# Key maxima of three cross attentions: two 64-row tiles side by side, two query tiles to an entry

**Profiler page.** The page is one execution under the profiler, slowest core; times in us unless marked ns, Lnnn a source line. Parts: engine busy times, 40 slices in busy tenths (PEclk is TensorE's granted clock), DMA queues, the critical chain, the costliest instruction groups (busy, mean ns, idle before and its releaser), DMA issues. The chain is left out here.

```text
span 2559.3 us, 43085 instructions
## 1 busy us (share of the span) xinstructions
PE 2271.8 (89%) x15574; PEld 1523.7 (60%) x15574; DVE 1581.3 (62%) x3722; ACT 1213.0 (47%) x2038; POOL 694.7 (27%) x868
## 2 busy tenths in 40 slices
PE   3789899998999999949999998799998798699995
PEld 2678644444445799924444443467665445589995
DVE  6635377884564221268999955666566555767775
ACT  7552246665342111126777774522443334257764
POOL 7010322321201033241111002000356310348861
PEclk8789978998998999957999999789999898699998
DMA  7000222220203299742131101031111210689995
GB/s 249 17 1 1 49 48 42 46 40 21 35 26 122 90 333 332 279 113 39 27 51 27 27 7 47 2 116 38 32 27 19 58 19 6 218 286 382 378 355 202
DMA packets 86519, 268.97 MB, mean 105 GB/s; under 512 B 25354, under 2 KB 43906, under 8 KB 70300
## 3 DMA queue, kind: packets, MB, share of 16 engines
q1 hardware_dynamic: 70628, 233.10, 29.3%
q0 software_dynamic: 15680, 33.12, 4.0%
HBM read 207.36 MB, written 23.94 MB: 90 GB/s over the span
## 5 line engine op out<-in xcount | busy, mean ns | idle before, releaser
L1678 ACT ACTIVATE prob<-st_ps 128x1024 f32<-128x1024 f32 x448 | 412.8, 934 | 157.4 <-PE st_ps L1539 155.7
L1698 DVE TENSOR_REDUCE cmax<-ring 128x1 f32<-128x512 f32 x640 | 400.2, 683 | 43.2 <-PE ring L1547 42.0
L3148 PE MATMUL A<-xbT,w 128*128 128x128 f32 x2512 | 302.4, 276 | 4.8 <-DMA w<-L3f_W_dram 2.4
L3148 PEld LDWEIGHTS A<-xbT,w 128*128 128x128 f32 x2512 | 291.2, 193 | 7.8 <-issue 3.9
L1586 PE MATMUL acc<-prob,v 128*32 128x256 f32 (+2 forms) x3200 | 262.8, 402 | 5.0 <-DVE byq L1730 4.1
L1539 PE MATMUL st_ps<-qst,kst 64*128 64x512 f32 (+3 forms) x560 | 135.6, 483 | 6.5 <-DMA qst<-parts 3.9
L1694 DVE CUSTOM_DVE_ANT_0 masked<-ring,causal_wide 128x512 bf16<-128x512 f32 (+3 forms) x256 | 113.3, 486 | 42.2 <-PE ring L1547 41.2
L1547 PE MATMUL ring<-kst,qst 48*128 48x512 f32 (+3 forms) x560 | 132.9, 401 | 3.7 <-DVE cmax L1694 1.8
L3052 POOL DMA_INDIRECT xT<-x_rows_dram,src x79 | 115.0, 1456 | 53.1 <-DVE src L3386 29.3
L1586 PEld LDWEIGHTS acc<-prob,v 128*32 128x32 f32 x3200 | 64.6, 109 | 108.2 <-issue 91.8
L3441 DVE TENSOR_TENSOR plain<-parts,A 128x512 f32<-128x512 f32 x39 | 26.9, 689 | 156.0 <-ACT parts L3261 156.0
(11 more groups left out here) (500 smaller groups left out, 5025.2 us busy)
## 6 DMA issues: line engine op xcount, KB each, us to landing
w<-L3f_W_dram SPq DMA_DIRECT2D x79, 1026.0 KB
w<-L1f_W_dram SPq DMA_DIRECT2D x39, 1536.0 KB
room<-y_rows_dram SPq DMA_DIRECT2D x8, 1024.0 KB, 10.6
kst<-parts SPq DMA_DIRECT2D x120, 64.0 KB, 2.4
qst<-parts SPq DMA_DIRECT2D x120, 64.0 KB, 2.4
gate<-L2f_gates_dram SPq DMA_DIRECT2D x5, 1536.0 KB, 7.2
first<-parts SPq DMA_DIRECT2D x96, 64.0 KB, 2.4
qT<-dense SPq DMA_DIRECT2D x84, 64.0 KB, 2.4
```

Of the source, the lines that this page charges most:

```text
L1678: act.activation(prob[:, step % PROBS, 2 * p:2 * p + 2, 0:n], st_ps[:, p, :, 0:n], ACT.Exp, scale=scale)\
L1698: dve.tensor_reduce(cmax[:, a, t:t + 1, k0 // CH], spot(key)[:, 0:k1 - k0], AX.X, ALU.max)\
L3148: mm = pe.matmul(A[:, j % 2 * 2 + a, f * TB:(f + 1) * TB], up_w(w[:, j % WB], a, k, f), xbT[:, j % 2, k, :], start=(k == 0), stop=(k == KT ...
```

**Starting point.**

| what | before |
|---|---|
| median time of three executions | 2561.57 us (2561.27 to 2561.71) |
| span of the profiled execution | 2559.3 us |
| TensorE matmuls, busy | 2271.8 us (89%) |
| TensorE weight loads, busy | 1523.7 us (60%) |
| VectorE, busy | 1581.3 us (62%) |
| maxima matmuls, line 2410 | 320 records (two per tile), 109.5 us busy, 441 ns each |
| maxima on VectorE, line 2537 | 160, 76.0 us busy, 478 ns each |
| layers' maxima matmuls, first and last start | 651.5 and 2119.4 us |

**Task.**

```python
q = _split_heads(query @ Wq.T)      # 16 heads of 16
k = _split_heads(key @ Wk.T)
v = _split_heads(value @ Wv.T)
scores = jnp.einsum('bhqd,bhkd->bhqk', q, k) * SCALE
scores = jnp.where(mask == 0, NEG, scores)
probs = jax.nn.softmax(scores, axis=-1)
attn = jnp.einsum('bhqk,bhkd->bhqd', probs, v)
return attn.transpose(0, 2, 1, 3).reshape(b, s, d) @ Wo.T
```

**Patch.** Each query tile's maxima come from two matmuls with 64 partitions each (two heads, 154 columns), the first into one bank and the second into the next. An entry is now two query tiles over both banks, with the mask added by two matmuls for both tiles (in layer 1 only for the first tile), and one VectorE maximum over 4 x 2 x 77 elements. The first entries of the lead-in also use the four banks of `st_ps`; from the tenth entry on all use the two banks of `max_ps`. In a step one entry stands ahead of the weighing and one behind it, on TensorE and VectorE alike.

```diff
--- before.py
+++ after.py
@@ -2276,7 +2276,9 @@
     NX = H // G // HU
     VW = 2 * HD
     TL = S // P
-    PER = TL + 1
+    ENT = TL // 2
+    PER = ENT + 1
+    EARLY = (0, 1, 2, 0, 2, 1, 0, 1, 2)
     LEAD = 2
     HALVES = S // CH
     units = [(b, u) for b in range(NB) for u in range(NX)]
@@ -2321,9 +2323,21 @@
             acc = psum(nc, inner, "acc", [P, CH])
             block = inner.enter_context(nc.Block())
 
-            def heads(ap):
-
-                return ap.rearrange("p (a m) -> p a m", a=HU)
+            def banks(e):
+
+                if e < len(EARLY) and EARLY[e] < 2:
+                    return st_ps[:, 2 * EARLY[e]:2 * EARLY[e] + 2, :]
+                return max_ps[:, :, :]
+
+            def four(e):
+
+                return banks(e).rearrange("p r (a c) -> p (r a) c", a=2)[:, :, 0:2 * M].rearrange("p a (t m) -> p a t m", t=2)
+
+            def read_before(e):
+
+                if e >= len(EARLY):
+                    return e
+                return max([i + 1 for i in range(e) if EARLY[i] == EARLY[e]], default=0)
 
             def placed_in(g):
 
@@ -2395,35 +2409,46 @@
                                        start=(k == 0), stop=(k == KT - 1))
                     mm.then_inc(s.q_ready, 1)
 
-                def piece(g, t):
+                def pieces(g, i):
                     b, u = units[g]
-                    e = g * PER + t
-                    if e >= 2:
-                        pe.wait_ge(s.max_done, e - 1)
+                    e = g * PER + i
+                    if read_before(e):
+                        pe.wait_ge(s.max_done, read_before(e))
+                    elif EARLY[e] < 2:
+                        pe.wait_ge(s.k_kept, min(NX, 2 * EARLY[e] + 2))
                     else:
                         pe.wait_ge(s.v_kept, 1)
-                    if t == 0:
+                    if i == 0:
                         pe.wait_ge(*placed_in(g))
                         pe.wait_ge(s.kbd_done, u * NB + b + 1)
-                    masked = kind != "xcausal" or t == 0
-                    to = max_ps[:, e % 2, 0:HU * M]
-                    mm = pe.matmul(to, qT[:, g % SLOTS, t * P:(t + 1) * P], kbd[:, u, b].rearrange("p a m -> p (a m)"),
-                                   start=True, stop=(not masked), skip_group_check=True)
-                    if masked:
-                        rows = env.causal_qk[:, 0:M] if kind == "xcausal" else mask.qk(b, t)
-                        mm = pe.matmul(heads(to), env.identb[:, :], over(rows, HU), start=False, stop=True, skip_group_check=True)
+                    to = four(e)
+                    for t in range(2):
+                        masked = kind != "xcausal" or (i == 0 and t == 0)
+                        for r in range(2):
+                            rows = slice(64 * r, 64 * (r + 1))
+                            mm = pe.matmul(to[:, 2 * r:2 * r + 2, t, :], qT[rows, g % SLOTS, (2 * i + t) * P:(2 * i + t + 1) * P],
+                                           kbd[rows, u, b, 2 * r:2 * r + 2, :], start=True, stop=(not masked), skip_group_check=True)
+                    for r in range(2 if kind != "xcausal" or i == 0 else 0):
+                        if kind == "xcausal":
+                            mm = pe.matmul(to[:, 2 * r:2 * r + 2, 0, :], env.identb[:, :], over(env.causal_qk[:, 0:M], 2),
+                                           start=False, stop=True, skip_group_check=True)
+                        else:
+                            mm = pe.matmul(to[:, 2 * r:2 * r + 2], env.identb[:, :], mask.qk(b, 2 * i).unsqueeze(1).broadcast_to([P, 2, 2, M]),
+                                           start=False, stop=True, skip_group_check=True)
                     mm.then_inc(s.max_ready, 1)
 
                 def turn(g):
-                    e = g * PER + TL
+                    e = g * PER + ENT
                     pe.wait_ge(s.max_done, e)
-                    pe.transpose(max_ps[0:HU * TL, e % 2, 0:P], negc[:, g % 2].rearrange("p a t -> p (a t)"), env.ident[:, :])\
+                    pe.transpose(max_ps[0:HU * TL, 0, 0:P], negc[:, g % 2].rearrange("p a t -> p (a t)"), env.ident[:, :])\
                       .then_inc(s.max_ready, 1)
 
                 def scores(g, h):
                     b, u = units[g]
                     hc = g * HALVES + h
                     masked = (kind == "xcausal" and h == 0) or kind == "xmask"
+                    if hc == 0:
+                        pe.wait_ge(s.max_done, len(EARLY) - 1)
                     for a in range(HU):
                         rows = slice(32 * a, 32 * (a + 1))
                         if hc and a % 2 == 0:
@@ -2462,11 +2487,11 @@
                 values()
                 for h in range(HALVES):
                     query(1, h)
-                for t in range(TL):
-                    piece(0, t)
+                for i in range(ENT):
+                    pieces(0, i)
                 turn(0)
-                for t in range(TL):
-                    piece(1, t)
+                for i in range(ENT):
+                    pieces(1, i)
                 pe.wait_ge(s.k_kept, NX)
                 pe.wait_ge(s.ones_ready, 2)
                 for hc in range(N * HALVES + 1):
@@ -2480,11 +2505,12 @@
                         if h == 0 and g + 1 < N:
                             turn(g + 1)
                     for gg in range(G):
-                        for t in range(4 * h + gg * 4 // G, 4 * h + (gg + 1) * 4 // G):
-                            if g + LEAD < N:
-                                piece(g + LEAD, t)
+                        if g + LEAD < N:
+                            pieces(g + LEAD, 2 * h + gg)
                         if hc:
                             weigh(*divmod(hc - 1, HALVES), gg)
+                    if G == 1 and g + LEAD < N:
+                        pieces(g + LEAD, 2 * h + 1)
 
             @block.scalar
             def _(act):
@@ -2531,18 +2557,17 @@
 
             @block.vector
             def _(dve):
-                def piece(g, t):
-                    e = g * PER + t
+                def pieces(g, i):
+                    e = g * PER + i
                     dve.wait_ge(s.max_ready, e + 1)
-                    dve.tensor_reduce(negc[:, g % 2, :, t], heads(max_ps[:, e % 2, 0:HU * M]), AX.X, ALU.max, negate=True)\
-                       .then_inc(s.max_done, 1)
+                    dve.tensor_reduce(negc[:, g % 2, :, 2 * i:2 * i + 2], four(e), AX.X, ALU.max, negate=True).then_inc(s.max_done, 1)
 
                 def turn(g):
-                    e = g * PER + TL
+                    e = g * PER + ENT
                     dve.wait_ge(s.max_ready, e + 1)
                     if g:
                         dve.wait_ge(s.c_loaded, 16 * HU * g)
-                    dve.tensor_copy(crow[:, :], max_ps[0:HU * TL, e % 2, 0:P]).then_inc(s.max_done, 1)
+                    dve.tensor_copy(crow[:, :], max_ps[0:HU * TL, 0, 0:P]).then_inc(s.max_done, 1)
 
                 def evacuate(g, h, gg):
                     b, u = units[g]
@@ -3571,7 +3597,7 @@
             with nc.cleanup_on_exit(), ExitStack() as right:
                 front = first_routed(right)
                 stacked_attention(nc, env, group("L2a_"), "full", float(D ** -0.5), 112, front, ahead=cross_weights("L2x_", wx))
-            mask = named(qk=staticmethod(lambda b, t: env.pad_qk[:, b, :]), kq=staticmethod(lambda b: env.pad_kq[:, b, :]))
+            mask = named(qk=staticmethod(lambda b, t: over(env.pad_qk[:, b, :], 2)), kq=staticmethod(lambda b: env.pad_kq[:, b, :]))
             right = ExitStack()
             with ExitStack() as ws:
                 split = expert_split(nc, ws, group("L2f_"), 3, 3, 128)
@@ -3609,7 +3635,7 @@
 
                 self_attention(nc, env, group("L3a_"), "window", float(HD ** -0.5), 176, front, masks=masks)
                 right.close()
-                mask = named(qk=staticmethod(lambda b, t: seen_qk[:, b, t, :]), kq=staticmethod(lambda b, lo, hi: seen_kq[:, b, lo:hi]))
+                mask = named(qk=staticmethod(lambda b, t: seen_qk[:, b, t:t + 2, :]), kq=staticmethod(lambda b, lo, hi: seen_kq[:, b, lo:hi]))
                 cross_attention(nc, env, group("L3x_"), "xmask", HD, float(HD ** -0.5), wx[:, :], 192, mask,
                                 route=named(Wr=d["L3f_Wr"], E=16, b=d["L3f_router_b"]))
```

**Outcome.** Faster: a run takes 0.55% less time than it did.

The changed kernel takes 2542.8 us (median of seven executions), the kernel before 2560.69 us (seven too, the three known before among them). The ratio on record is 0.9945 with a 95% interval of 0.9931 to 0.9959, so it is faster by about 14 us (0.0055 x 2560.69; the interval is 10 to 18 us, and the two medians alone differ by 17.9). The profiled executions differ by more, 2559.3 against 2534.5 us, 24.8 us. What goes beyond the attentions lies outside the change: most of it, 6.3 us, from the end of the layer-3 attention to the end of the program, where nothing was changed and the two profiles need 418.7 and 412.4 us. The attentions themselves are therefore compared stretch by stretch.

What follows compares the result with a forecast made beforehand. TensorE was taken to set the pace where the change acts. Lead-ins saving 12 us and steps saving 14 us sum to 26 us, all on the path, giving 2536 us, range 2521 to 2551.

Steps and rivals of the forecast that it cites:

- TensorE sets the pace of the attentions, and they lie on the path: Cross attentions of three layers: TensorE sets the pace, attentions run one after the other, so all 26 us saved count.
- An entry's products take 0.64 us, up to 0.9 where the loads show: Maxima matmuls of two query tiles: side-by-side halves take half of 1.28 us, up to 0.9 with doubled weight loads showing.
- The mask adds 0.25 us to an entry: Masked two-tile entries on TensorE: the mask costs some 0.25 us on top of about 0.64 us for the products.
- VectorE's maximum takes an estimated 0.8 us: VectorE's read of 616 elements per entry: estimated 0.8 us, 0.9 with hand-over, scaled from 512 elements in 683 ns.
- The lead-ins save 12 us, with VectorE as their limit: Start of each attention, eight entries on three bank pairs: VectorE becomes the limit; 8 x 0.38 plus 16 x 0.55 us saved.
- Twenty-eight steps save 0.5 us each, 14 us, the rest turning into waits on the one bank pair: Steady part, 12, 4 and 12 steps: 0.5 us saved each; TensorE waits as the second entry is read after the evacuation.
- The way to end slower, unhidden loads at 1.8 us an entry: Eight 189 ns loads per entry not hidden: 80 entries at about 1.8 instead of 1.4 us, 2594 us; slower had 0.06.

**Why the prediction was right in its direction and too large in its sum.**

The main cause of the measured 14 us is that the two 64-row halves of a tile run side by side on TensorE: two tiles take 0.73 us instead of 1.24 without a mask, and 1.10 instead of 1.45 with one. With the same kernel and all 128 partitions in every half, so that they run one after the other, the kernel took 1.0026 times the time of before: the three attentions then need 320.8 us, against 299.5 with the change and 313.1 before. Fewer and wider hand-overs to VectorE alone thus gain nothing. The side-by-side run is worth 21 us, and the rest of the change, entries of two tiles over one pair of banks, gives 8 of them back. The forecast was 2536 us, 26 less than before. That the measured 2542.8 us lie within its range of 2521 to 2551 is in part luck: of the forecast gain little more than half came.

- *TensorE sets the pace of the attentions, and they lie on the path.* Right: the attentions became 13.5 us shorter in the profiles, and the timed executions 14 us.
- *An entry's products take 0.64 us, up to 0.9 where the loads show.* Measured 0.73, in the range, but the doubled loads are not what shows. The eight records start as four pairs. Between the later ones are 0.13 us, half of the 0.26 us between the records of 308 columns before the change, so this pace halved as forecast. What did not halve are the entry's two ends: the second pair starts 0.235 us after the first, and what follows 0.22 us after the fourth, some 0.2 us more in all than at the pace of the pairs, and as much as with all 128 partitions. With 39 of the 77 keys computed (78 columns) and the same loads the pairs still started 0.11 us apart and an entry took 0.61 us, so halving the columns again saves only a sixth. The 1.28 us for two tiles that the forecast halved also hold the end of the last matmul, which runs on beside what follows; from start to start it was 1.24. At the full clock a load lasted 0.187 us in both. The Trainium skill ("TensorE: Matmul & The Clock Gate", section "LDWEIGHTS (loading the stationary operand)") says that a weight load depends on its columns and not on the rows it fills; the traces agree, with a median of 187 ns for 64 rows by 128 columns and 189 ns for 128 by 128.
- *The mask adds 0.25 us to an entry.* Too small: 0.37 us in layers 2 and 3 (2084.62 to 2084.99). The change did not make it dearer: before it the masks of two tiles took 0.14 and 0.22 us (2082.53 to 2082.67, 2083.18 to 2083.40).
- *VectorE's maximum takes an estimated 0.8 us.* Right: 0.80 us.
- *The lead-ins save 12 us, with VectorE as their limit.* They saved 9.0. With products at 0.73 and mask at 0.37 a masked entry costs TensorE 1.10 us, more than the 0.9 us of VectorE's hand-over, so TensorE stayed the limit in layers 2 and 3, which saved 2.7 and 3.2 us where 4.4 each were forecast; and TensorE idles 0.9 to 1.3 us for the last maximum before the first turn (0.57 before the change), which was in no term.
- *Twenty-eight steps save 0.5 us each, 14 us, the rest turning into waits on the one bank pair.* This is the step of the prediction that failed, in size: the steps saved 6.3 us, 0.22 each. One part is the entries themselves. By the measured 0.51 us that an entry without a mask saves, 0.42 with the mask on its first tile and 0.35 with a full one, the 56 entries of the steps save an estimated 23 us ahead of all waits; by the forecast sizes it would be 33. The other part are added waits, into which an estimated 17 of the 23 us went. The prediction left room for about as many (33 less 14), but for a cause that showed mainly in layers 1 and 2: the maximum that stands behind the evacuation. It missed that the turn also uses the pair: the next entry has to wait for VectorE's copy, 0.65 us from turn to entry instead of 0.12, after 14 turns, some 7 us in all. So a surcharge on the entry and a wait that it did not name, not more waiting than it allowed for, made the sum too large. With the turn written to a free corner of a score bank the steps became 3.8 us shorter. With the maximum cut to 39 of 77 keys layer 1 became 5.3 us shorter (3.0 of it in the steps), layer 3 1.9 us (0.5 in the steps). The Trainium skill ("TensorEngine Tiling (Array Packing)", section "PSUM Bottleneck") warns that after a 4x speed-up of TensorE by tiling the copy out of PSUM may become the limit. Here the products became 1.7 times as fast; in layer 1 the trace agrees, with waits for the maximum, in layer 3 TensorE's own work remained the limit.
- *Nothing was foreseen of the clock.* In layer 1 the waits of the lead-in were followed by some 7 us at a lower granted clock. They took 1.7 us of the gain from the first scores to the next turn (3.1 us became 4.8) and 0.9 us in the lead-in, whose last two entries needed 2.40 us instead of 1.46.
- *The way to end slower, unhidden loads at 1.8 us an entry,* did not come. Above the times of before came only the kernel whose halves could not run side by side and the one with both entries ahead of the weighing (2561.34 us, beside 2555.14).

What stays open is how the rest of the lost gain splits among the waits: the two edits that shortened them, the turn in another bank and the shorter maximum, were not run together. Nor do the runs show what the longer ends of an entry consist of.

**What to carry to other kernels.**

Two matmuls of half the partitions can run side by side, but price a group of them by its pace and its two ends: here the pace halved with 154 columns, while some 0.2 us an entry at the ends stayed and made 0.73 us of 0.52. Fewer columns still gained little. When both halves need a bank of their own and double buffering goes, list every user of that bank pair, small ones like a transpose and its copy too, and put other work between a write and the next. Compare stretches of the trace rather than whole spans when the gain is of the size by which executions differ.

**What the runs showed of the hardware.**

In two places TensorE's granted clock fell after stretches in which it had waited often. The first is layer 1: stretches of it with the change (busy us of each engine with counts, then clock, DMA share, GB/s):

```profile
652.00:657.00 5.00, 2.79 (x33) 1.92 (x29) 4.62 (x10) 0.00 (x1) 2.07 (x4) 0.91 0.58 103
657.00:664.00 7.00, 7.00 (x32) 3.84 (x33) 2.15 (x3) 1.93 (x2) 0.00 (x0) 0.58 0.03 6
664.00:690.00 26.00, 23.26 (x180) 10.24 (x179) 14.89 (x27) 10.33 (x12) 5.99 (x12) 1.00 0.13 23
```

TensorE was busy 2.79 of 5 us in the first stretch and was granted 0.58 in the second, near the lower of its levels of 1.2 and 2.4 GHz, although it was then busy all the time. Before the change TensorE was busy 10.07 of the 12 us of the lead-in, and the clock kept 1.00:

```profile
652.00:664.00 12.00, 10.07 (x35) 4.94 (x34) 8.37 (x19) 1.97 (x2) 2.08 (x4) 1.00 0.26 46
```

The second place is the run with both entries of a step ahead of the weighing, where layer 3 had a wait of 0.89 us in every step: they added some 10 us, and the lower clock that set in at 2090 some 16. So a kernel with more waits can lose more than their length, though no run here shows that the waits are the cause. With only 39 of the 77 keys computed, layer 2 ran at 0.50 after a lead-in with a single TensorE wait of 0.58 us, and took 90.4 us, 11 more than with all of them. The changed kernel has a wait of 0.89 us in the same place, and its clock stayed at 1.00 through the steps. The stretch with 39 keys:

```profile
1552.00:1585.00 33.00, 31.68 (x164) 11.34 (x164) 14.80 (x28) 11.18 (x10) 10.84 (x10) 0.50 0.01 2
```
